# First loads from two queues, no filling products ahead of the first turn, clearings behind the key spreading

**Trace summary.** The page is one execution under the profiler, slowest core; times in us unless marked ns, Lnnn a source line. Parts: engine busy times, 40 slices in busy tenths (PEclk is TensorE's granted clock), DMA queues, the critical chain, the costliest instruction groups (busy, mean ns, idle before and its releaser), DMA issues.

```text
span 290.6 us, 7187 instructions
## 1 busy us (share of the span) xinstructions
PE 254.7 (88%) x2591; PEld 187.8 (65%) x2591; DVE 228.9 (79%) x674; ACT 150.3 (52%) x340; POOL 112.6 (39%) x138
## 2 busy tenths in 40 slices
PE   4757799689998968999999999687999999999994
PEld 4644446567765824565547676564569989669994
DVE  3789978785979899948996776997999976686433
ACT  2330286337657510583718787126754578645661
POOL 5592067819293920000101011322145773533641
PEclk9988799779999997999999999869999999999999
DMA  6922034603345210111001101010013020220121
GB/s 199 340 85 64 7 121 139 190 28 110 109 137 172 84 45 1 56 42 31 9 5 29 41 5 38 2 29 2 3 70 151 0 111 5 111 111 2 58 91 37
DMA packets 16762, 20.85 MB, mean 72 GB/s; under 512 B 1908, under 2 KB 13304, under 8 KB 16728
## 3 DMA queue, kind: packets, MB, share of 16 engines
q1 hardware_dynamic: 16728, 20.40, 21.5%
HBM read 11.41 MB, written 0.52 MB: 41 GB/s over the span
## 4 chain that ended last, share of the span: by engine, by line
PE 37%; DVE 20%; issue 4%; ACT 2%; POOL 1%; DVEq 0%; ACTq 0%
DVE MX L1595 7%; PE ps L986 5%; PE ps L988 4%; PE ps L987 4%; PE ps L1165 4%; PE ps L1283 3%; PE ps L1135 3%; PE ps L1313 2%; PE ps L1137 2%; DVE stat L1543 1%; DVE X L1579 1%; DVE room L1765 1%; ACT room L1366 1%; PE ps L1069 1%; PE ps L1136 1%
## 5 line engine op out<-in xcount | busy, mean ns | idle before, releaser
L1366 ACT ACTIVATE room<-ps 128x384 f32<-128x384 f32 (+1 forms) x96 | 44.5, 532 | 13.6 <-PE ps L1137 7.3
L1595 DVE TENSOR_REDUCE MX<-ps 128x8 f32<-128x512 f32 (+2 forms) x80 | 49.8, 682 | 1.9 <-PE ps L1107 1.4
L958 POOL TENSOR_TENSOR wl<-wraw,wh 128x512 f16<-128x512 f32 (+2 forms) x30 | 34.4, 1174 | 33.1 <-DVE wh L1480 33.1
L815 POOL TENSOR_TENSOR room<-room 128x512 f16<-128x512 f32 x28 | 32.4, 1163 | 36.6 <-ACT room L1412 36.4
L932 POOL TENSOR_SCALAR rstd<-mv 128x2 f32<-128x2 f32 x28 | 7.4, 265 | 78.0 <-DVE mv L1546 77.8
L1765 DVE TENSOR_TENSOR room<-ps,hr 128x512 f32<-128x512 f32 x28 | 19.0, 685 | 13.6 <-ACT hr L1406 11.6
L997 PE MATMUL ps<-cst 128*128 128x128 f32 x100 | 22.3, 371 | 7.0 <-DMA cst<-in_const 4.1
L997 PEld LDWEIGHTS ps<-cst 128*128 128x128 f32 x100 | 19.6, 277 | 9.4 <-DVE MX L1595 4.6
L1406 ACT ACTIVATE hr<-ps 128x512 f32<-128x512 f32 x28 | 16.8, 599 | 14.4 <-PE ps L988 11.8
L1412 ACT CAST room<-room 128x512 f16<-128x512 f32 x28 | 17.3, 620 | 10.8 <-DVE room L1765 9.4
L1050 PE MATMUL ps<-cst,lnx 128*128 128x128 f32 x64 | 13.4, 293 | 9.6 <-issue 3.1
(11 more groups left out here) (224 smaller groups left out, 732.3 us busy)
## 6 DMA issues: line engine op xcount, KB each, us to landing
wraw<-in_weights SPq DMA_DIRECT2D x8, 768.0 KB, 4.2
wraw<-wh SPq DMA_DIRECT2D x6, 384.0 KB, 3.0
wraw<-wl SPq DMA_DIRECT2D x6, 384.0 KB, 3.7
QS<-tH SPq DMA_DIRECT2D x24, 64.0 KB, 2.0
QS<-tL SPq DMA_DIRECT2D x12, 64.0 KB, 2.0
hr<-xs SPq DMA_DIRECT2D x12, 64.0 KB, 1.9
rowb<-in_rows SPq DMA_DIRECT2D x1, 708.0 KB, 3.8
wraw<-in_weights SPq DMA_DIRECT2D x1, 576.0 KB, 6.3
```

Source lines behind the costliest of these rows:

```text
L815: return engine.tensor_tensor(hlo[:, g, k % NPV, :], hh[:, g, k % 2, :], hhi[:, g, k % NPV, :], ALU.subtract)
L958: nc.gpsimd.tensor_tensor(wl[:, cols], wraw[:, i % 2, first:end], wh[:, cols], ALU.subtract).then_inc(w_ready, 1)
L1366: nc.scalar.activation(probabilities(a, b, u), src[:, 0:width], ACT.Exp, scale=SCALE[a]).then_inc(pr_ready, 1)
L1595: nc.vector.tensor_reduce(o, v, AX_X, ALU.max).then_inc(max_read, 1)
```

**Starting point.**

| | before |
|---|---|
| median of three runs | 294.77 us (292.86 to 295.01) |
| the profiled execution's own time | 292.43 us |
| its span | 290.6 us |
| PE busy | 254.7 us (88%) |
| DVE busy | 228.9 us (79%) |
| ACT busy | 150.3 us (52%) |
| POOL busy | 112.6 us (39%) |
| mean granted TensorE clock | 0.957 |

**Task.**

```python
x = x + _L0_xattn_ref(_layernorm(x), ctx, ctx, Wq, bq, Wk, bk, Wv, bv, Wo, bo)   # 64 keys
x = x + _L0_ffn_ref(_layernorm(x), ...)     # 8 experts + a shared one, all computed
x = x + _L1_xattn_ref(_layernorm(x), ctx, ...)
#   causal attention over x's 256 tokens, then attention over ctx, then a square layer
x = x + _L1_ffn_ref(_layernorm(x), ...)     # routed experts of 512 hidden units + a shared one
```

```python
k = ctx @ Wk.T + bk;  v = ctx @ Wv.T + bv;  q = _layernorm(x) @ Wq.T + bq
A = softmax(einsum('bhsd,bhtd->bhst', q, k) / sqrt(8))
out = einsum('bhst,bhtd->bhsd', A, v)
```

**Patch.** The context and the first piece of the weights are loaded from ScalarE's queue; SyncE's queue starts with the first half of x, then the constants, then the second half of x. The filling products ahead of the step `ctx`, the turn of the context, are left out. GpSimd's `kbs_zero` and `bo_add` each wait first for the signal of the first key spreading. The scheduler's assumed arrival of the first normalization's input goes from 7.0 to 4.5.

```diff
-ARRIVES = {"ctx": 4.5, ..., ("ln_stats", "x0"): 7.0, "bo_add": 10.0, "kbs_zero": 8.5}
+ARRIVES = {"ctx": 4.5, ..., ("ln_stats", "x0"): 4.5, "bo_add": 10.0, "kbs_zero": 8.5}
...
-            sp.dma_start(cx, ctx.rearrange("(t p) d -> p t d", p=P)).then_inc(in_ctx, 16)
+            xg = x.rearrange("(g t p) d -> p g t d", g=G, p=P)
+            sp.dma_start(X[:, 0], xg[:, 0]).then_inc(in_x[0], 16)
             sp.dma_start(cst[:], const).then_inc(in_cst, 16)
-            piece(0)
-            xg = x.rearrange("(g t p) d -> p g t d", g=G, p=P)
-            for g in range(G):
-                sp.dma_start(X[:, g], xg[:, g]).then_inc(in_x[g], 16)
+            sp.dma_start(X[:, 1], xg[:, 1]).then_inc(in_x[1], 16)
...
                 elif kind == "kbs_zero":
+                    pool.wait_ge(kb_ready, nth[("kblocks", 0, 0)])
...
                 elif kind == "bo_add":
+                    pool.wait_ge(kb_ready, nth[("kblocks", 0, 0)])
...
-                if e in idle:
+                if e in idle and kind != "ctx":
                     keep_running(e)
...
         @block.scalar
         def _(sc):
             step = [0]
+            sc.dma_start(cx, ctx.rearrange("(t p) d -> p t d", p=P)).then_inc(in_ctx, 16)
+            sc.dma_start(wraw[:, 0, 0:USED[0]], weights[:, 0:USED[0]]).then_inc(in_w[0], 16)
```

More of the change, by code:

```diff
@@ L57 @@
 LEVEL = 4096.0
-ARRIVES = {"ctx": 4.5, "masks1": 5., "bias": 7., ("split", 0): 5.5, "split": 14.0, ("ln_stats", "x0"): 7.0, "bo_add": 10.0, "kbs_zero": 8.5}
+ARRIVES = {"ctx": 4.5, "masks1": 5., "bias": 7., ("split", 0): 5.5, "split": 14.0, ("ln_stats", "x0"): 4.5, "bo_add": 10.0, "kbs_zero": 8.5}
 PRESSING = {
```

**Estimate beforehand.** In the first 24 us a chain of small steps, not an engine's work, was taken as the limit. Gains of 3 + 2.8 + 2.3 = 8.1 us, less about 2, left some 6: 288.8 us, 8 times in 10 between 284.0 and 293.5.

**Effect.** The edit saved 0.82% of the run time.

The change made the kernel a little faster: 291.23 us median (290.70 to 292.19, 8 runs) against 293.39 us (292.72 to 295.01, 8 runs), a ratio of 0.9918 with a 95% interval of 0.9890 to 0.9946. That is 2.2 us. (The three runs of the kernel before that are given ahead of the prediction are among these eight; their median of 294.77 us lay 1.4 us higher.) The profiled execution took 290.82 us with a span of 288.9 us.

What follows compares the result with a forecast made beforehand.

Steps and rivals of the forecast that it cites:

- those within 1%: Outcome case for the whole kernel: time within 1% of before, chance 0.16; faster by over 1% had 0.74, slower 0.10.
- The earlier turn of the context: Kernel start: without fillers the context's turn starts near 4.3 us, so the keys' projection comes about 3 us earlier.
- Scaling and spreading set free: Before the first maximum: GpSimd work put behind the spreading saves about 2.8 us on the scaling, 2.3 on the spreading.
- Two us taken back: Deduction of about 2 us from the 8.1 us sum, for late transfers and GpSimd work beside the first maxima.
- Late transfers: 9 to 15 us: transfers at 0.97 of capacity, so key and query stacks land not before about 15 to 16.
- GpSimd's work beside the first maxima: First attention: 8 to 9 us of moved GpSimd work lies beside the first maxima and their small scalings.
- Behind them the work should simply move earlier: After the start: work is dense and moves earlier with the some 6 us that remain, weight loads following the splits.
- The reordering of all lists: Whole kernel: assumed arrival 7.0 to 4.5 can reorder every engine's list; with new waits and clearings, about 298 us.

**Why the prediction was right in direction and too large in size.**

Main cause: **the gain is GpSimd's work no longer holding VectorE in front of the key spreading.** With only the two waits added, the kernel took 290.39 us for 293.95 (ratio 0.9876); with everything else of the change and without the waits, 293.66 us (0.9989).

The forecast was 288.8 us, 6 us faster, with a range of 284.0 to 293.5. Measured were 291.23 us, 2.2 us (0.8%) faster: direction and range held, the size was nearly three times too large, and the outcome lies among those within 1%, which had been given a chance of 0.16. That the range held says little, as it also took in the kernel before (293.39 us). In what follows, the lead is how much earlier a step of the changed kernel starts than the same step before, and the first maximum is the first product for the maxima of the first attention. Point by point:

**The earlier turn of the context, put at 3 us: the step that failed.** It was worth nothing. The forecast took the twenty filling products for pure delay, and the turn they delayed for the limit of the keys' projection. The turn did come 3.3 us earlier, at 5.21 us for 8.50. But VectorE, through which every step of the start passes, starts its list only when the constants are there (5.34 us for 4.20; they were issued at 1.23 us in both kernels, now with half of x ahead of them and the first weights beside them, which is the likely reason and was not tried alone), has hardly a gap from then on (5.69 of the 6 us from 9 to 15 busy), and reaches the context at 10.86 us. The kernel before had shown this already: its last product for the keys, at 11.37 us, waited for VectorE's split of the bias and not for the context, whose turn had ended at 9.14. The first key transfer was issued at 13.05 us for 12.09, later than before. With the fillers put back the turn came at 9.54 us and the kernel took 290.09 us, not more than the 291.23 without them.

**What the fillers did was not in the forecast.** Without them TensorE does the first projections at 0.42 us each, 0.21 apart, instead of 0.27 and 0.11, until 15.5 us. The spacing is twice as long, which fits the lower of TensorE's two clock levels (1.2 for 2.4 GHz); ahead of those products TensorE had been idle from 7.2 to 11.4 us. In three profiles of this order without the fillers the last product of 0.42 us started at 14.70, 15.31 and 16.94 us and the first maximum came at 19.28, 19.51 and 20.38 us. With the fillers back it came at 18.83, and the time was 290.09 for 291.23 us, ratios of 0.9854 and 0.9918 whose intervals overlap slightly, so that the fillers help the start is shown and that they help the time is likely. The Trainium skill, "TensorE: Matmul & The Clock Gate", section "What's actually happening", says that "the default state is throttled, and activity releases the throttle"; the durations here agree with it, 0.42 us without the fillers and 0.27 with them.

**Scaling and spreading set free, put at 2.8 and 2.3 us: the cause right, the close sum partly luck.** The scaling fell from 3.12 to 0.34 us (2.78), the spreading from 3.62 to 1.70 (1.92 and not 2.3). With the waits alone the first maximum came at 19.28 us for 24.33, a lead of 5.05 against the 5.1 of these two terms: 1.92 us of it are the shorter spreading and 3.13 its earlier start (17.43 us for 20.56). The scaling's 2.78 us are not all of that: a small step ahead of it had been held too, by about 1.1 us, which the forecast did not count, and how the rest adds up to 3.13 was not worked out. In the kernel before:

```profile
14.54 1.24 DVE L1551 SCALAR_TENSOR_TENSOR shift<-mv,rstd 128x1 f32<-128x1 f32 x1
```

With the waits alone the same step took 0.16 us. It is the running beside GpSimd and not the order of the steps: with the waits both steps are short in either order, without them both are long, 3.12 and 3.75 us, in the new order too. The Trainium skill, "SBUF — State Buffer", section "Who interferes with whom", says that copies, casts and tensor_scalar in VectorE's two-port modes and GpSimd's instructions exclude each other for a whole instruction, and that reductions never do. The trace agrees on both: two small scalings took 1.86 us beside a clearing and 0.25 without one, while five reductions took 3.08 us beside `bo_add` and the clearing, and 3.08 us in the kernel before, where GpSimd was empty.

**Two us taken back: 1.6 of them came, for one of the two reasons given.** Late transfers were expected to cost and did not: the key transfers landed at about 15 to 16 us as forecast, but 1.9 us after issue (3.2 before), and the spreading started at 17.67 us behind VectorE's own list without a wait for them. GpSimd's work beside the first maxima was expected to cost, and did: a small scaling took 1.86 us for 0.24, so the lead fell from 4.82 to 3.20 us. With the clearings put behind that scaling it took 0.25 us, and the next one took 1.74.

**"Behind them the work should simply move earlier": nearly.** The same steps in the same order kept their distance to within 0.3 us from 66 us to the end, but before that the lead fell from 3.2 to 1.7 us, and in a second profile of the same kernel from 3.4 to 2.3. Both times TensorE's granted clock was at its lower level for longer than before in a stretch where TensorE's results were awaited: 0.50 from 56 to 62 us and 0.87 from 62 to 68 in the one (before: 0.57 and 1.00), 0.57 from 28 to 36 us in the other (before: 0.79). Such a loss comes and goes with the execution: in the second profile the expert stage lost nothing, and the kernel with everything but the waits, whose first maximum had not moved, took 1.8 us more from the first reciprocal to the expert stage than the kernel before (26.87 for 25.05). That the low clock costs there is read from those rows; no run held the clock fixed, and there is one profile of the kernel before, so how much of it the change causes on average stays open. The gain of the timed medians, 2.2 and 2.6 us, lies between the lead of 3.2 to 3.4 us and what the two profiles kept, 1.7 and 2.3.

**The reordering of all lists, the way to 298 us: it did not come.** The order of work differs only in the first 18 us and is the same from there to the end. With the old order, and the rest of the change in place, the first maximum came at 21.00 us for 19.51 and the kernel took 291.92 us (ratio 0.9940, 0.9916 to 0.9964): the new order did no harm, and whether it helped stays open, since the intervals overlap and the first maximum also came at 20.38 us in an execution with the new order.

**What to carry to other kernels.**

A step that takes many times its twin's duration while another engine runs beside it is a target that can be priced in one subtraction; find what runs beside it, and look also where that work lands after the move, since here 1.6 us of 4.8 were handed to the next small scaling. Before counting on an earlier operand, find the engine that is busy without a gap between it and the goal: here VectorE, and 3.3 us of earlier turn were worth nothing. And measure parts of a bundled change one by one: the two waits alone gave 3.6 us, the whole bundle 2.2 to 2.6 (with intervals that just overlap).

**What the runs showed of the hardware.**

Filling products that nobody reads shortened real ones from 0.42 to 0.27 us at the start of the kernel, and taking them out brought no gain. The clock column of the profile did not show it: it has 1.00 for 9 to 15 us in both kernels, while the spacing of the products was 0.21 us in one and 0.11 in the other; at the start of a span the durations are the better witness.

A held VectorE instruction can be held over two GpSimd instructions that follow each other closely. The GpSimd rows of the kernel before, 14 to 24 us:

```profile
14.48 2.53 POOL L952 TENSOR_TENSOR act<-X,rowb 128x512 f32<-128x512 f32 x2
16.90 3.71 POOL L936 MEMSET kbs<- 128x2048 uint32 x2
```

The scaling of 3.12 us was started at 15.71 us, as the second addition began, and ended at 18.83, past the end of the additions at 17.01 and about with the end of the first clearing: it was held across the change from one GpSimd instruction to the next, and came through only at the pause between the two clearings, where GpSimd waits for its own signal. It need not go so: the small step ahead of it, held from 14.54 us, ended at 15.78, with the end of the first addition, although the second followed at once. These are one case of each, and the profile's spans on GpSimd are rough.
